# A selective-scan block between two expert layers: how delta, dx and the C rows reach all partitions

**Profiler page.** The page is one execution under the profiler, slowest core; times in us unless marked ns, Lnnn a source line. Parts: engine busy times, 40 slices in busy tenths (PEclk is TensorE's granted clock), DMA queues, the critical chain, the costliest instruction groups (busy, mean ns, idle before and its releaser), DMA issues.

```text
span 2008.5 us, 25684 instructions
## 1 busy us (share of the span) xinstructions
PE 1916.1 (95%) x7888; PEld 816.3 (41%) x7888; DVE 1673.4 (83%) x2553; ACT 1241.0 (62%) x1867; POOL 1633.2 (81%) x1623
## 2 busy tenths in 40 slices
PE   7999899999999999999999999999999999999999
PEld 3444333444334443343434433444344334334444
DVE  4645898899999998899999999899998989997533
ACT  4435667666776676676766766666667666664322
POOL 3646788898888899888988999788898898988454
PEclk9999999999999999999999999999999999999999
DMA  6001110210020002100110012000200120010000
GB/s 244 0 1 35 40 22 22 60 31 19 22 61 27 21 22 56 40 22 16 45 50 22 22 33 57 27 22 22 67 23 16 32 64 27 22 32 6 1 6 6
DMA packets 43338, 68.46 MB, mean 34 GB/s; under 512 B 13632, under 2 KB 14400, under 8 KB 42816
## 3 DMA queue, kind: packets, MB, share of 16 engines
q1 hardware_dynamic: 43200, 66.82, 11.6%
HBM read 45.80 MB, written 4.19 MB: 25 GB/s over the span
## 4 chain that ended last, share of the span: by engine, by line
PE 40%; DVE 12%; issue 7%; POOL 5%; ACT 5%; SPq 3%; DMA 0%; DVEq 0%; ACTq 0%; POOLq 0%
PE bank L488 40%; DVE arena L949 3%; DVE bank L939 3%; POOL arena L1060 2%; DVE hid L920 2%; POOL hid L1049 2%; DVE route L836 2%; ACT arena L750 2%; SPq L444 2%; SPq L439 1%; ACT L783 1%; ACT silu_g L758 1%; SPq L455 0%; ACT L799 0%; DMA arena<-bc_rows 0%
## 5 line engine op out<-in xcount | busy, mean ns | idle before, releaser
L1049 POOL TENSOR_TENSOR hid<-hid,rw 128x512 f32<-128x512 f32 x704 | 895.8, 1285 | 167.6 <-DVE hid L920 127.1
L758 ACT ACTIVATE silu_g<-bank 128x512 f32<-128x512 f32 x736 | 426.7, 596 | 623.6 <-PE bank L488 620.5
L488 PE MATMUL bank<-hid,wd 128*128 128x512 f32 x1472 | 759.0, 599 | 15.6 <-DVE x L929 8.0
L1060 POOL TENSOR_TENSOR arena<-arena 128x512 f32<-128x512 f32 x512 | 653.1, 1277 | 114.5 <-DVE arena L949 41.6
L920 DVE SCALAR_TENSOR_TENSOR hid<-bank,silu_g 128x512 f32<-128x512 f32 x736 | 488.2, 680 | 253.5 <-PE bank L488 150.7
L488 PE MATMUL bank<-xh,wu_high 128*128 128x512 f16 x1440 | 431.0, 381 | 40.7 <-DVE hid L920 39.1
L488 PE MATMUL bank<-xh,wg_high 128*128 128x512 f16 x1472 | 442.0, 382 | 16.2 <-ACT silu_g L758 12.6
L939 DVE TENSOR_TENSOR bank<-bank,arena 128x512 f32<-128x512 f32 x512 | 354.7, 693 | 25.4 <-PE bank L488 19.1
L488 PEld LDWEIGHTS bank<-hid,wd 128*128 128x128 f32 x1472 | 271.5, 190 | 158.1 <-issue 53.3
L949 DVE TENSOR_TENSOR_SCAN arena<-arena,carry,bank 128x512 f32<-128x512 f32 x256 | 327.7, 1280 | 9.0
L750 ACT ACTIVATE arena<-arena,a_neg 128x512 f32<-128x512 f32 x512 | 327.4, 710 | 1.4
(11 more groups left out here) (102 smaller groups left out, 847.7 us busy)
## 6 DMA issues: line engine op xcount, KB each, us to landing
arena<-bc_rows SPq DMA_DIRECT2D x512, 64.0 KB, 2.0
arena<-m_sq SPq DMA_DIRECT2D x128, 64.0 KB, 2.0
arena<-m_cent SPq DMA_DIRECT2D x128, 64.0 KB, 2.0
arena<-weights_in SPq DMA_DIRECT2D x11, 512.0 KB, 11.3
wd<-wd_in SPq DMA_DIRECT2D x2, 1472.0 KB, 12.4
bc_rows<-bc_sb SPq DMA_DIRECT2D x8, 256.0 KB, 2.2
out<-x SPq DMA_DIRECT2D x8, 256.0 KB, 2.1
x<-x_in SPq DMA_DIRECT2D x1, 1792.0 KB, 20.0
```

What stands on the lines that cost most here:

```text
L488: return pe.matmul(dst, lhsT, rhs, start=start, stop=stop)
L758: act.activation(silu_g[to, t % S_RING * BLK:(t % S_RING + 1) * BLK], bank[of, at(("g", t)), :], ACT.Silu, scale=1.0 / WS).then_inc(s_silu, 1)
L1049: pool.tensor_tensor(h, h, rw[:, j % 2 * BLK:(j % 2 + 1) * BLK], ALU.mult).then_inc(s_hid, 1)
L1060: pool.tensor_tensor(s, s, c_row[u % C_RING], ALU.mult).then_inc(s_term, 1)
```

**Starting point.**

| | before |
|---|---|
| median of 3 runs | 2007.21 us (2006.14 to 2010.03) |
| the profiled execution | 2010.34 us, its span 2008.5 us |
| TensorE matmul busy | 1916.1 us (95%) |
| VectorE busy | 1673.4 us (83%) |
| GpSimd busy | 1633.2 us (81%) |
| ScalarE busy | 1241.0 us (62%) |
| transfers of the C rows | 512 of 64 KB |
| transfers of delta and of dx into `arena` | 128 and 128 of 64 KB |

**Task.**

```python
x = silu(conv)
delta = softplus(x @ W_delta + b_delta)
Bm = x @ W_B + b_B
Cm = x @ W_C + b_C
dA = exp(delta[..., None] * A)                          # [b, t, 128 channels, 64 states]
dBx = delta[..., None] * Bm[:, :, None, :] * x[..., None]
# over t:
h = dA_t * h + dBx_t
y_t = einsum('bdn,bn->bd', h, C_t)
```

**Modification.** Delta and dx of a block are first stored to a DRAM scratch, in which the four groups of a channel's partition stand side by side (32 rows of 8 KB), and are then loaded by one transfer each that repeats the 32 rows four times over the partitions. The four C-row transfers of a unit become one. SyncE's program now has the B/C store and the copying of a block in the macro in which the other engines have these steps, and behind the C-row load of that macro, where before it had them in macros 12 and 14 of the block, ahead of it. ScalarE's step that overwrites `m_cent` and `m_sq` in the next block waits for the two stores in place of the copies, and VectorE waits for dx once a block in place of once for each group.

```diff
+        delta_rows, dx_rows = [nc.dram_tensor(name, [NBLK, CH, WAYS * BLK], F32).ap() for name in ("delta_rows", "dx_rows")]
...
             def replicate(n):
+                for ready, rows, source, stored in ((s_dl, delta_rows, m_sq, s_dlst), (s_dx, dx_rows, m_cent, s_dxst)):
+                    sp.wait_ge(ready, n + 1)
+                    sp.dma_start(rows[n].rearrange("p (c e) -> c p e", c=WAYS), source[:, :]).then_inc(stored, 16)
                 if n >= 2:
                     sp.wait_ge(s_scan, WAYS * SETS * (n - 1))
-                sp.wait_ge(s_dl, n + 1)
-                for c in range(WAYS):
-                    for s in range(WAYS):
-                        sp.dma_start(rep[n % 2][c][s * CH:(s + 1) * CH, :], m_sq[c * CH:(c + 1) * CH, :])\
-                            .then_inc(s_rep[n % 2], 16)
-                sp.wait_ge(s_dx, n + 1)
-                for c in range(WAYS):
-                    for s in range(WAYS):
-                        sp.dma_start(rep[n % 2][WAYS + c][s * CH:(s + 1) * CH, :], m_cent[c * CH:(c + 1) * CH, :])\
-                            .then_inc(s_rep_x[n % 2][c], 16)
+                for rows, to, stored, done in ((delta_rows, rep_delta, s_dlst, s_rep), (dx_rows, rep_dx, s_dxst, s_rep_x)):
+                    sp.wait_ge(stored, 16 * (n + 1))
+                    sp.dma_start(to[n % 2], rows[n].unsqueeze(0).broadcast_to([WAYS, CH, WAYS * BLK])).then_inc(done[n % 2], 16)
...
-                for s in range(WAYS):
-                    row = STATE + WAYS * q + s
-                    sp.dma_start(c_row[u % C_RING][s * CH:(s + 1) * CH, :],
-                                 bc_rows[row:row + 1, n * BLK:(n + 1) * BLK].broadcast_to([CH, BLK]))\
-                        .then_inc(s_crow[u % C_RING], 16)
+                rows = bc_rows[STATE + WAYS * q:STATE + WAYS * (q + 1), n * BLK:(n + 1) * BLK]
+                sp.dma_start(c_row[u % C_RING], rows.unsqueeze(1).broadcast_to([WAYS, CH, BLK])).then_inc(s_crow[u % C_RING], 16)
...
-            store_bc(0)
-            replicate(0)
+            for step in sorted((BC, EXPS), key=lambda step: MIXED_STEPS[0][step]):
+                (store_bc if step == BC else replicate)(0)
             for u in range(C_RING):
                 load_c_rows(u)
             for m in range(MACROS):
-                n, k = m // SETS + 1, m % SETS
-                if n < NBLK:
-                    if k == 12:
-                        store_bc(n)
-                    if k == 14:
-                        replicate(n)
                 if m + C_RING - 1 < MACROS and m:
                     load_c_rows(m + C_RING - 1)
+                n = m // SETS + 1
+                if n < NBLK:
+                    if IN_MACRO[MIXED_STEPS[n][BC]][0] == m:
+                        store_bc(n)
+                    if IN_MACRO[MIXED_STEPS[n][EXPS]][0] == m:
+                        replicate(n)
...
                 if step == LN_MEAN:
                     act.wait_ge(m_mean, n + 1)
                     if n:
-                        act.wait_ge(s_rep[(n - 1) % 2], 16 * WAYS * WAYS * ((n - 1) // 2 + 1))
-                        for c in range(WAYS):
-                            act.wait_ge(s_rep_x[(n - 1) % 2][c], 16 * WAYS * ((n - 1) // 2 + 1))
+                        act.wait_ge(s_dlst, 16 * n)
+                        act.wait_ge(s_dxst, 16 * n)
...
-                if q == 0:
-                    dve.wait_ge(s_rep_x[n % 2][c], 16 * WAYS * (n // 2 + 1))
+                if q == 0 and c == 0:
+                    dve.wait_ge(s_rep_x[n % 2], 16 * (n // 2 + 1))
```

More of the change, by code:

```diff
@@ L150 @@
 LN_MEAN, LN_VAR, LN_RSTD, LN_SPREAD, LEFT, RIGHT, TAP, CONV, CONV_X, DELTA, BC, EXPS = range(12)
+MIXED_STEPS = []
 for _n in range(NBLK):
@@ L170 @@
         longer(_steps[_s], _length)
+    MIXED_STEPS.append(_steps)
     for _s, _at in _steps.items():
@@ L258, in macaron @@
         rep = [[part(WAYS * (D_RING + U_RING), 2 * WAYS * n + k) for k in range(2 * WAYS)] for n in range(2)]
+        rep_delta, rep_dx = [[arena[:, (WAYS * (D_RING + U_RING) + 2 * WAYS * n + k) * BLK:
+                                    (WAYS * (D_RING + U_RING) + 2 * WAYS * n + k + WAYS) * BLK] for n in range(2)]
+                             for k in (0, WAYS)]
         c_row = [part(WAYS * (D_RING + U_RING + 4), k) for k in range(C_RING)]
@@ L328, in macaron @@
             "delta_ready", "dx_ready", "b_high", "b_low", "bc_ready"))
-        s_rep, s_bcst = [[sem(f"{name}{k}") for k in range(2)] for name in ("delta_replicated", "bc_stored")]
-        s_rep_x = [[sem(f"dx_replicated{k}_{c}") for c in range(WAYS)] for k in range(2)]
+        s_rep, s_rep_x, s_bcst = [[sem(f"{name}{k}") for k in range(2)] for name in (
+            "delta_replicated", "dx_replicated", "bc_stored")]
+        s_dlst, s_dxst = sem("delta_stored"), sem("dx_stored")
         s_crow = [sem(f"c_row_loaded{k}") for k in range(C_RING)]
@@ L745, in decays @@
                 if q == 0:
-                    act.wait_ge(s_rep[n % 2], 16 * WAYS * WAYS * (n // 2 + 1))
+                    act.wait_ge(s_rep[n % 2], 16 * (n // 2 + 1))
                 for c in range(WAYS):
@@ L1053, in term @@
                 if c == 0:
-                    pool.wait_ge(s_crow[u % C_RING], 16 * WAYS * (u // C_RING + 1))
+                    pool.wait_ge(s_crow[u % C_RING], 16 * (u // C_RING + 1))
                 s = state[WAYS * (u % U_RING) + c]
```

**Predicted.** The prediction took TensorE, about 8 us idle in each 200, as the bound. It added 4 to 5 us at the first block start and 3 us at six later waits, took 7 us, and gave 2000 us, range 1991 to 2007.

**Effect.** The edit cost 6.4% of the run time.

The changed kernel takes 2136.75 us (median of 4 runs, 2132.57 to 2144.37), beside 2007.38 us for the kernel before: a ratio of 1.0641, with a 95% interval from 1.0626 to 1.0656. It is 129 us slower.

A forecast was written before the change was run, and what follows sets the result against it.

The forecast's parts named there:

- What bounds the kernel: Mid-kernel, TensorE is busy 192 of 200 us; the change can win only from its about 8 us idle.
- SyncE's issues hold up the C rows: At block starts, 32 copies hold SyncE's queue 20.8 us, next block's C rows behind; GpSimd waits 9.1 us in the first.
- the two loads of 1 MB need about 9 us: First block start: the delta and dx loads, at about 240 GB/s, are in by about 200 us.
- The stores and the issues, taken at some 4 us together: First block start: issues and the stores' landing take some 4 us after 186.3 us, before the loads' 9 us.
- The sum for the gain, 7 to 8 us: Whole kernel: TensorE's gain at the first block start plus a quarter of six later waits; 7 us taken.
- 4 to 5 us at the first block start: Most of GpSimd's 9.1 us wait for its first C rows goes, worth 4 to 5 us to TensorE.
- 3 us at the six later waits: Six later GpSimd waits for C rows total 12.1 us; a quarter, 3 us, counted as gain.
- The other side: Eight block starts: DRAM trip and large loads delay copies, VectorE and GpSimd wait 1 to 2 us more; 2016 us, slower 0.08.
- The single C-row load wins nothing and costs nothing: Within a block, fewer C-row issues win nothing, as nothing waits for them there.

**Why the prediction was wrong.**

**The main cause.** The prediction was 2000 us, and the kernel took 2136.75 us in place of 2007.38 us. The two loads that bring delta and dx of a block back from DRAM have 4 as their slowest (outermost) dimension, and each runs on four of the 16 DMA engines. In the changed kernel the engines' mean busy share stands at 0.25 to 0.26 through the loads, at 70 to 99 GB/s, with four packets in flight nearly all the time. With nothing but these two loads cut into four each, of 32 rows of 8 KB, the share is 1.03 at 237 GB/s, and the kernel takes 2002.36 us, 0.9972 of the kernel before (0.9960 to 0.9983), in place of 1.0641. Cut into four the other way, so that 4 stays the slowest dimension, it takes 2105.34 us (one run) at a share of 0.26. The Trainium skill states in "DMA: Bandwidth & Descriptors", section "Why a DMA increments its semaphore by 16 and not by 1", that a transfer gets the largest number of engines up to 16 that divides the slowest dimension of both of its sides. That makes four for the loads of the change and for those cut the other way, and 16 for those of 32 rows, and the shares agree with it.

**What bounds the kernel: right in the main.** The prediction said that TensorE, with some 8 us idle in 200 us, sets the time, and that the change can win only from its idle time. The 129 us are 116.5 us more idle time and 12.4 us more busy time at a lower granted clock (0.966 in place of 0.995). For a loss by the clock the prediction had no term.

**SyncE's issues hold up the C rows: right, but not always those of the next block.** The prediction put 20.8 us on the 32 issues of a block's copies, and counted on the C rows behind them being issued earlier. They are, at 195.6 us in place of 205.8 us at the first block start. From the second block on, the C rows behind the copying are those of the last units of the running block, in both programs of SyncE, and not those of the next block as the prediction has it.

**The step that failed: "the two loads of 1 MB need about 9 us".** The 240 GB/s behind it were extrapolated from a busy share of 0.36 to a full one. As a rate that is nearly right for transfers that are spread over all 16 engines: 217 GB/s with all transfers cut, where dx was in 11.9 us after the first load was issued, and 237 GB/s with the two loads cut, where it took 12.4 us. The prediction took for granted that the new loads would be spread like that, and the shapes in the diff say otherwise. At the first block start of the changed kernel dx was in at 219.0 us, 26.6 us after the delta load was issued at 192.4 us. The C rows stood behind it, and GpSimd's first term began at 221.4 us in place of 209.9 us. GpSimd's waits for C rows rose from 21.2 us in all to 149.3 us, 18.7 us for each of the eight copyings. At the first start TensorE stood still for 16.8 us, for ScalarE and VectorE, which waited for delta and dx themselves. At the later ones GpSimd, waiting for C rows, held back the hidden rows or a small step of its own, and TensorE stood still for 13.3 to 18.5 us each time. It then ran at a granted clock of 0.50 for a while.

**The stores and the issues, taken at some 4 us together: off, and harmless.** The stores too have 4 as their slowest dimension. The delta load went out 6.2 us after the delta store, and the dx load 8.7 us after the delta store. With the stores single and only the loads cut, the time is the same as with all cut (2002.36 and 2002.16 us).

**The sum for the gain, 7 to 8 us (4 to 5 us at the first block start, 3 us at the six later waits): about right in size, for transfers that this kernel doesn't have, and with some luck.** With every transfer cut into four of 32 rows the kernel takes 2002.16 us, 0.9968 of the kernel before (0.9955 to 0.9981), some 6.4 us less. The two terms were off in opposite ways. By one profiled execution of each, it takes 183.8 us in place of 185.5 us from the delta step of the first block (GpSimd's addition that makes delta) to that of the second, a gain of about 1.8 us where 4 to 5 were counted. From there to the last block's delta step it takes 1227.8 us in place of 1234.3 us, 6.5 us where 3 were counted. Runs of the kernel before differ by up to 9.4 us, so this division is rough.

**The other side: right in kind, wrong by a factor of 14.** As its way to a slower kernel the prediction named the trip by DRAM and the large loads with the C rows behind them, and gave 1 to 2 us a block start and 2016 us, some 9 us more than before, at a chance of 0.08. It is 129 us, 16 us a start. The path of that risk was seen, but not that the loads run on four engines. The trip by DRAM itself is not part of the loss: it stands as it is in the kernel of 2002.16 us.

**The single C-row load wins nothing and costs nothing: right.** Alone on the kernel before it gives 1.0011 (0.9999 to 1.0022).

**What to carry to other kernels.**

Before merging small transfers into a large one, read the slowest dimension of its two sides as written. Here it was 4, where each of the small ones had 32, and the two large loads took 26.6 us where the 32 small ones were issued in 20.8 us, each landing 2.0 us (median) after its issue. Check it on the trace by the busy share of the DMA engines during the transfer. Here a share that stood flat at 0.25 with work waiting went with a slowest dimension of 4, and the cure was to cut the transfer along that dimension, not across it. A wait names the transfer that landed last, so look at what SyncE issued ahead of it before blaming its form.

**What the runs showed of the hardware.**

- With a slowest dimension of 4 the loads moved 70 to 102 GB/s at a mean share of 0.25 to 0.27, with 32 they moved 217 to 237 GB/s at about 1.0. Beside the changed kernel's 82 and 99 GB/s at the first block start that is 2.2 to 2.9 times the rate from four times the engines.
- In the same loads a packet of 8 KB took 309 ns (median, first block start) in the changed kernel, with four in flight, and about 600 ns in the kernel with all transfers cut, with 16 in flight. A fourfold number of packets at twice the time each fits the rates above. What slows them was not tried.
- In the kernel with the delta and dx loads cut so that 4 stays the slowest dimension (rows of 2 KB), the issue of four dx loads took 10.95 us, where the four dx loads of 32 rows of 8 KB took 1.70 and 1.81 us. SyncE itself was held up while its earlier loads were being worked off. What held it was not tried.
- At the first block start TensorE stood still from 205.3 to 216.1 us. In this time its granted clock fell from 1.00 to 0.50 (the 1.2 GHz level). It was still 0.50 from 224 to 226 us, with TensorE busy all the time again, and 1.00 from 228 us. A granted clock of 0.50 is also seen from 420 to 430 us, at the second.
